# Attention with a relative window, and an expert layer: second part of quad 2's row maxima made earlier, near-key rows loaded in two separate halves

## The edit

GpSimd now calls `second_part(b, 2)` after the first of the four `add_emb_v` of the batch, and no longer after the fourth. TensorE's transpose and ScalarE's copy for quad 2 go from step 9 to step 4 of quad 1; those for quad 3 go from step 8 to step 9 of quad 2. `relative(m, 0)` and `near_logits(b, 0)` go from step 7 (TensorE: 6) to step 8 (TensorE: 7) of quad 2. The second half of `k_near` is issued after `pack(nxt, 1)`, the first half stays after `pack(nxt, 0)`. The waits that keep the uses of bank `m` apart follow the new order.

```diff
-            def load_k_near(b):
+            def load_k_near(b, half):
 
-                wait(sp, S["kv_saved"], line(b, 32, 32))
-                for half in range(2):
-                    n = slice(half * TB // 2, (half + 1) * TB // 2)
...
+                if half == 0:
+                    wait(sp, S["kv_saved"], line(b, 32, 32))
+                n = slice(half * TB // 2, (half + 1) * TB // 2)
...
                     for q in range(QUADS - 1):
                         pack(nxt, q, line(b, units, UNITS * (q + 1)))
-                        if q == 0:
-                            load_k_near(nxt)
+                        if q < 2:
+                            load_k_near(nxt, q)
...
-                    if (q, u) == (2, 6):
+                    if (q, u) == (2, 7):
                         pe.wait_ge(S["o_raw_ready"], o_count)
                         relative(m, 0)
...
                     if q > 0:
-                        if q == 1 and not last:
-                            pe.wait_ge(S["nat_ready"], TB * (b + 2))
-                        elif q == 3 and not last:
+                        if q == 1:
+                            pe.wait_ge(S["cT_ready"], c_count + 1)
+                        elif q == 2:
+                            pe.wait_ge(S["o_raw_ready"], o_count - 1)
+                        elif last:
+                            pe.wait_ge(S["cT_ready"], c_count)
+                        else:
                             pe.wait_ge(S["near_ready"], 2 * (b + 2))
-                        else:
-                            pe.wait_ge(S["cT_ready"], c_count)
                         transpose_o(b, q - 1)
-                if u == (10, 9, 8, 9)[q]:
+                if u == (10, 4, 9, 9)[q]:
...
                     elif q < QUADS - 1:
-                        if q == 2 and not last:
+                        if q == 2 and last:
+                            pe.wait_ge(S["o_raw_ready"], o_count)
+                        elif q == 2:
                             pe.wait_ge(S["near_ready"], 2 * (b + 1) + 1)
+                        elif last:
+                            pe.wait_ge(S["cT_ready"], c_count)
                         else:
-                            pe.wait_ge(S["o_raw_ready"], o_count)
+                            pe.wait_ge(S["nat_ready"], TB * (b + 2))
                         transpose_c(b, q + 1)
...
-                        if u == (10, 9, 8, 9)[q]:
+                        if u == (10, 4, 9, 9)[q]:
                             if q < QUADS - 1:
                                 copy_c(b, q + 1)
...
                 for n in range(TB):
                     add_emb_v(b, n)
-                second_part(b, 2)
+                    if n == 0:
+                        second_part(b, 2)
...
-                            if (q, u) in ((2, 7), (2, 15)):
-                                near_logits(b + 1, (u - 7) // 8, m)
+                            if (q, u) in ((2, 8), (2, 15)):
+                                near_logits(b + 1, (u - 8) // 7, m)
```

More of the change, by code:

```diff
@@ L300, in load_v_near @@
                 sp.dma_start(v_near[:, :, :], windows(v_rows, b)).then_inc(S["v_near_in"], 16)
-            def load_k_near(b):
-                wait(sp, S["kv_saved"], line(b, 32, 32))
-                for half in range(2):
-                    n = slice(half * TB // 2, (half + 1) * TB // 2)
-                    src = part(k_rows, b, 0, T * E).rearrange("(n p e) -> p n e", p=P, e=E)[:, n, :]
-                    src = bass.AP(tensor=src.tensor, offset=src.offset, ap=[list(src.ap[0]), list(src.ap[1]), [1, J * E]])
-                    sp.dma_start(k_near[:, n, :], src).then_inc(k_near_in[half], 16)
+            def load_k_near(b, half):
+                if half == 0:
+                    wait(sp, S["kv_saved"], line(b, 32, 32))
+                n = slice(half * TB // 2, (half + 1) * TB // 2)
+                src = part(k_rows, b, 0, T * E).rearrange("(n p e) -> p n e", p=P, e=E)[:, n, :]
+                src = bass.AP(tensor=src.tensor, offset=src.offset, ap=[list(src.ap[0]), list(src.ap[1]), [1, J * E]])
+                sp.dma_start(k_near[:, n, :], src).then_inc(k_near_in[half], 16)
             def save_parts(b):
@@ L342, in _ @@
             pack(zero, 0, 0)
-            load_k_near(zero)
+            for half in range(2):
+                load_k_near(zero, half)
             for q in range(1, QUADS - 1):
```

## What the kernel has to compute

```python
q, k, v = shape((xn @ Wq + bq) * SCALING), shape(xn @ Wk + bk), shape(xn @ Wv + bv)   # 16 heads of 8
attn_weights = einsum('btd,bsd->bts', q, k)
rel_logits = einsum('btd,md->btm', q, rel_k[0])           # 9 positions around the diagonal, WINDOW = 4
attn_weights = attn_weights + _rel_to_abs(rel_logits)
attn_probs = softmax(attn_weights, axis=-1)
attn_output = einsum('bts,bsd->btd', attn_probs, v)
attn_output = attn_output + einsum('btm,md->btd', _abs_to_rel(attn_probs), rel_v[0])
x = x + (attn_output @ Wo + bo) + _L0_ffn_ref(xn, ...)    # 8 experts, top 2, capacity by sorted choice
```

## Baseline

| what | value |
|---|---|
| time, median of 3 runs | 760.56 us (756.39 to 760.88) |
| the profiled execution: its own time, its span | 754.76 us, 753.0 us |
| busy: TensorE, VectorE, ScalarE, GpSimd | 86%, 66%, 50%, 64% of the span |
| mean granted TensorE clock | 0.914 |
| chain that ended last, by engine | TensorE 44%, DMA 6%, VectorE 4%, ScalarE 2% |

### Its profile

How to read it: one execution, slowest core, us unless ns; L and a number is a source line. 1 busy time by engine, 2 the same in 40 slices (tenths; PEclk the granted TensorE clock), 3 DMA queues, 4 the chain that set the end, 5 groups by cost and what they waited for, 6 DMA issues and landing times.

```text
span 753.0 us, 13300 instructions
## 1 busy us (share of the span) xinstructions
PE 645.7 (86%) x3953; PEld 290.0 (39%) x3957; DVE 499.3 (66%) x976; ACT 378.8 (50%) x708; POOL 479.7 (64%) x425
## 2 busy tenths in 40 slices
PE   4399987989788977999799979997999799798997
PEld 2176332433233322443244324432443234232466
DVE  5368998879989898766576557665766566641111
ACT  3142554655435653565456545654555555547521
POOL 3380719956686449956598659864995499358800
PEclk9755989999979996999899989998999989979999
DMA  5763261055300670036302750165006600601011
GB/s 168 211 200 135 72 194 40 34 176 146 111 3 33 199 194 37 33 101 209 121 20 70 205 168 11 42 225 165 22 34 205 179 32 33 183 5 58 29 57 56
DMA packets 39759, 79.34 MB, mean 105 GB/s; under 512 B 3468, under 2 KB 22828, under 8 KB 39727
## 3 DMA queue, kind: packets, MB, share of 16 engines
q1 hardware_dynamic: 29902, 73.51, 32.4%
q10 hardware_dynamic: 9824, 5.42, 2.4%
HBM read 63.62 MB, written 14.75 MB: 104 GB/s over the span
## 4 chain that ended last, share of the span: by engine, by line
PE 44%; DMA 6%; DVE 4%; issue 4%; ACT 2%; ACTq 1%; DVEq 0%
PE pv_bank L472 11%; PE st_bank L458 8%; PE s_bank L445 8%; DMA Q<-cT 6%; PE st_bank L460 2%; PE s_bank L447 2%; DVE neg_limits L1073 2%; ACT PT L743 2%; PE m L417 1%; PE m L480 1%; PE m L423 1%; PE pv_bank L668 1%; PE m L668 1%; PE st_bank L653 1%; PE s_bank L653 1%
## 5 line engine op out<-in xcount | busy, mean ns | idle before, releaser
L1073 DVE TENSOR_REDUCE neg_limits<-s_bank 128x1 f32<-128x512 f32 x512 | 339.6, 683 | 167.1 <-PE s_bank L447 165.2
L743 ACT ACTIVATE PT<-st_bank 128x512 f32<-128x512 f32 x512 | 292.3, 598 | 225.7 <-PE st_bank L460 221.9
L458 PE MATMUL st_bank<-Q,K 74*128 74x512 bf16 x512 | 205.5, 403 | 40.9 <-DMA Q<-cT 26.4
L445 PE MATMUL s_bank<-K,Q 74*128 74x512 bf16 x512 | 210.9, 415 | 19.0 <-DMA K<-k_parts_dram 11.9
L472 PE MATMUL pv_bank<-PT,vaug 128*9 128x512 f32 x1024 | 144.8, 639 | 3.5 <-ACT PT L743 0.9
L868 POOL TENSOR_TENSOR qk_prod<-k_near,nat 128x1152 f32<-128x1152 f32 x32 | 84.9, 2653 | 74.4 <-DMA k_near<-k_rows 74.4
L445 PEld LDWEIGHTS s_bank<-K,Q 74*128 74x128 bf16 x512 | 53.9, 105 | 187.9 <-DVE neg_limits L1073 77.5
L447 PE MATMUL s_bank<-band_b,ident_b 128*128 128x132 bf16 (+1 forms) x512 | 120.6, 236 | 0.0
L460 PE MATMUL st_bank<-band_b,ident_b 128*128 128x136 bf16 (+1 forms) x512 | 117.7, 230 | 0.0
L458 PEld LDWEIGHTS st_bank<-Q,K 74*128 74x128 bf16 x512 | 51.9, 101 | 124.5 <-ACT PT L743 46.5
L924 POOL TENSOR_TENSOR v_near<-v_near,rest_data 128x1152 f32<-128x1152 f32 x32 | 77.6, 2458 | 9.2 <-DMA v_near<-v_rows 9.2
(11 more groups left out here) (184 smaller groups left out, 677.4 us busy)
## 6 DMA issues: line engine op xcount, KB each, us to landing
k_near<-k_rows SPq DMA_DIRECT2D x16, 1152.0 KB, 14.3
v_near<-v_rows SPq DMA_DIRECT2D x8, 2304.0 KB, 15.2
Q<-q_parts_dram SPq DMA_DIRECT2D x32, 288.0 KB
K<-k_parts_dram SPq DMA_DIRECT2D x96, 96.0 KB
q_parts_dram<-q_parts SPq DMA_DIRECT2D x24, 128.0 KB, 7.8
k_parts_dram<-k_parts SPq DMA_DIRECT2D x24, 128.0 KB, 6.9
k_rows<-nat ACTq DMA_DIRECT2D x8, 256.0 KB, 3.6
v_rows<-nat ACTq DMA_DIRECT2D x8, 256.0 KB, 3.9
```

Source lines behind the costliest of these rows:

```text
L445: pe.matmul(bank, Q[0:ROWS, q, g, n * P:(n + 1) * P], K[0:ROWS, q, g, :], start=True, stop=True)
L458: pe.matmul(bank[:, :], K[0:ROWS, q, g, n * P:(n + 1) * P], Q[0:ROWS, q, g, :], start=True, stop=True)
L743: act.activation(PT[:, n, g, :], st_bank[u % 2][:, :], ACT.Exp).then_inc(S["exp_ready"], 1)
L1073: dve.tensor_reduce(neg_limits[:, q, u // TB, u % TB:u % TB + 1, 0], s_bank[u % 4][:, :], AX.X, ALU.max, negate=True).then_inc(S["max_read ...
```

## Expected

TensorE was taken as the bound, standing once a batch for the maxima's store: 3.6 + 2 = 5.6 us, less 2.3 given back, leaves 3.3; 7 x 3.3 = 23 us, 760.6 - 23 = 737 us, range 720 to 754.

## Timing with the edit

Change in run time: +3.5%.

The changed kernel takes 784.52 us (median of 4 runs, 782.81 to 787.6) against 758.47 us for the kernel before on the same chip: 1.035 times as long, 95% interval 1.0293 to 1.0407. The mean granted clock of TensorE fell from 0.914 to 0.884. The profiled execution took 787.6 us, its span is 785.8 us; the one of before took 754.76 us, so the two traces lie 33 us apart where the medians lie 26 us apart.

The account below looks back on a forecast made before the run.

Parts of the forecast that it names:

- The stop at quad 2: Quad 2's first score tile on TensorE waits 4.03 us for the maxima's store; with an earlier store landing by about 519, it goes.
- 2 us of lost clock: Behind the wait at quad 2's start, TensorE's clock is 0.50 for 4 us, so 4.00 busy us do the work of about 2.
- comes off but for 2.3 us: Given back per batch at quad 2: 2 us to the near keys' chain, 0.3 us to bank m; 3.3 us remain saved.
- the 39 us: Full cost of TensorE's wait for the maxima's store at quad 2: about 5.6 us a batch, lost clock included.
- this chain: Near keys' load, two products and halvings (about 8 us), then VectorE's sums before score banks are freed; 2 us a batch given back.
- The first half lands 3 us earlier: First half of the near keys, whose products started at 522.48 when it landed, should land some 3 us earlier.
- the second half lands near 530: Second half of the near keys queues behind a pack, lands near 530; its sums come hardly earlier than before.
- Four score banks cover 4 to 5 us of that: Four score banks cover 4 to 5 us of the wait for the near keys' second half and its sums on VectorE.
- 0.3 us a batch for closer waits on bank `m`: Closer waits on bank m after the operations move take back 0.3 us a batch.
- strongest way to the other side: Second half up to 6 us later than needed; VectorE, then TensorE stop, clock drops: 766 us; slower by over 1%: 0.06.
- Seven batches alike: The saving of 3.3 us holds in each of the seven batches that load near keys for the next: 23 us.

## Review

### Why the prediction was wrong

The change was forecast to save 23 us (760.6 to 737 us, 85% sure of a gain); it cost 26 us (758.47 to 784.52 us, ratio 1.035). The main cause is the second half of the near-key rows (`k_near`). It was moved from right behind the first half to behind the next quad's pack (the loads of `Q` and `K` for a quad of the next batch), and is now issued 14.7 us after the first half (25.6 us in batch 0). GpSimd's third product of near-key rows with q, VectorE's third sum of such products, the near logits that now stand behind that sum, and TensorE's transpose of quad 3's maxima all wait for it in a row. With the two halves issued together again, and all the rest of the change kept, the kernel took 756.68 us, 0.997 of the kernel before; the split alone, put into the kernel before, made it 1.016. The order of near logits and third sum makes the rest of the 1.035, but only with the split: with the halves together the kernel took 0.997 of the kernel before with that order and 0.996 without it.

Point by point:

- *The stop at quad 2 is there and the earlier store removes it.* Right, and one stop is 3.6 us on the mean, as it said. But it stood in six batches and not in seven, 21.3 us of the 26.4 us of waits for stores: batch 0 had none, and 3.8 us belong to another store, in the last batch. After the change 0.3 us of the 21.3 were left, with the second part made after one value addition. Not only the late transpose had made the store late, but also the traffic in its way: with only the second half of the near-key rows moved, and the store left in its late place, all waits for stores fell from 26.4 to 7.0 us.
- *The stop costs 3.6 us and 2 us of lost clock a batch, 5.6 us, and comes off but for 2.3 us.* Here the sum failed, in what it took as given back. The stop hid the next one. With only the early second part and store kept (halves together, near logits ahead of the third sum) the kernel took 754.25 us, 0.996 of the kernel before with an interval that reaches 1.0002: of the 39 us nearly nothing came back. VectorE then stands 4.80 us for the first near-key product, TensorE runs out of score banks, and the granted clock is 0.50 from 516 to 526 us where it was 0.50 from 523 to 528 us. The prediction named this chain and priced it at 2 us a batch; it took back nearly all of the 5.6 us.
- *The first half lands 3 us earlier; the second half lands near 530, its sums come hardly earlier than before.* The first half came 2.2 us earlier. The second was forecast too early. By distance from the first pack's issue, the third product started 28.5 us after it in the kernel before (532.33 - 503.80) and was to start some 26 to 27 us after it; it starts 30.2 us after it (561.88 - 531.70). The load is issued only when quad 1 has ended and its pack of five DMAs is out (546.38 to 550.92), and its product starts 11 us later.
- *Four score banks cover 4 to 5 us of that.* This is the step that turned the sign. The banks cover only waits that reach TensorE through them. The edit also moves the first near logits to step 8, where VectorE's program has them behind the third sum, and the transpose at step 9 waits for them in TensorE's own order; the prediction had 0.3 us a batch for closer waits on bank `m` and nothing for this order. TensorE's waits there rose from 3.8 to 24.3 us, 2.9 us a batch, and the lower clock behind them comes on top. With only these two lines exchanged the changed kernel took 765.67 us, 19 us less. The prediction's strongest way to the other side, at 766 us and with a chance of 0.06 for any loss over 1%, had the late half and the standing VectorE, but not this wait; for the change as it was made it is 19 us short.
- *Seven batches alike.* The prediction multiplied one batch by seven. In the profiled executions 13 of the 33 us lie in batch 0, which had no stop at the store to win back. There the second half comes 25.6 us after the first and TensorE waits 9.19 us for the near logits. GpSimd's delayed additions also slow three gate operations of VectorE from 1.8 to 6.6 us together, and quad 1 takes 26.0 us instead of 20.4; but with the halves issued together they do so too, and the batch as a whole then loses 1.3 us.

What holds the start of quad 2 once the store is early, two more runs show. TensorE needs there the store of the maxima, the near-key rows by way of GpSimd and VectorE, and the pack of the next batch's `K`, and all three are asked for around quad 1. With the store early, the near-key products were waited for (35.8 us of VectorE's time). With both near-key loads also ahead of the pack, that wait fell to 3.8 us, six waits of TensorE for the pack appeared (20.3 us), and the time was 749.75 us, 0.989 of the kernel before. That pack was late because SyncE, which issues in program order, stood at the near-key loads ahead of it for a store of the rows (36.0 us in 7 waits): it went out 5 us later than without this order. The same load order in the kernel before gave 0.992. Near-key loads issued from another engine's queue, which would keep this wait away from the pack, were not tried.

### What to carry to other kernels

Before a stop is priced at its full length, find for each engine what arrives next behind it: here three transfers were wanted at the same moment, and each that was made earlier uncovered the next. A load cut in two should be issued by the time at which its consumer needs the second part, and not behind the next wait that happens to stand in the issuing engine's program; a load moved forward can hold up what is behind it if it brings a wait of its own. When operations move between steps, read the order inside the step on every engine: a wait that reaches an in-order engine directly has none of the slack of the buffers between them.

### What the runs showed of the hardware

GpSimd's value additions and VectorE's two-input operations in SBUF held each other up in batch 0: VectorE's operations of 0.68, 0.68 and 0.41 us took 2.32, 2.28 and 2.01 us beside three additions, and these took 8.53 us together, where the median of one is 2.41 us; a maximum read from PSUM took 0.68 us in the same stretch. The Trainium skill, page "SBUF — State Buffer", section "Who interferes with whom", says that a VectorE instruction with two SBUF inputs contends with a GpSimd instruction that reads SBUF, and that the shared port pair is an exclusive lock; the trace agrees, since each of the three lasts nearly as long as an addition does.

While only a pack is under way, the DMA share is 0.19 at 75 to 80 GB/s, three engines of sixteen; with near-key rows in flight it reaches 1.02 at 275 GB/s. By the Trainium skill, page "DMA: Bandwidth & Descriptors", section "Rules for kernel authors", an outermost dimension smaller than 16, such as a leading broadcast of a few copies, confines a DMA to at most that many engines; the trace agrees, as the packs write three copies by a leading dimension of 3 and a share of 0.19 is that of 3 engines in 16. That a pack spread over all engines would end the queueing at quad 2 was not tried.

The granted clock fell to 0.50 with stops of TensorE of quite different length, in windows of 1 us of batch 5. In the kernel before a wait of 4.03 us ended at 523.67, and the clock was 0.50 from 523 to 528 us. With only the early second part and store kept, a wait of 2.06 us ended at 516.62, and it was 0.50 from 516 to 526 us. In the changed kernel it stayed at 1.00 with a wait of 1.76 us that ended at 553.76; with one of 3.45 us, ended at 559.21, it was 0.50 from 560 to 562 us, and with one of 3.24 us, ended at 567.26, from 567 to 573 us.
